# Graph attention and normalised adjacency: transposed copies of x and adjacency from the host, row sums by products with ones

## The edit

The host also passes `x.T` and `adj.T`. ScalarE casts a tile of `adj.T` straight into the mask MT, with the column sum accumulated on the way; the transposes of x and mask, the product with W_seq·a, the mask operation and the running column sum are gone. Scores are VectorE products and sums. Row sums of adjacency are products of ones with MT, four per tile into four banks, tile n - 6 behind sequence product n. Empty rows are found from them and filled in during head 0 (and taken out by exclusive or later). Maxima over partitions come by transpose instead of by GpSimd. The degrees are worked out after head 0. Shortened to what is spoken of:

```diff
+    for name in ('x', 'adj'):
+        a = _np.ascontiguousarray(_np.asarray(inputs[name]).T)
...
+            def load_adj(t):
+                if t >= NA:
+                    sp.wait_ge(adjb_done, t - NA + 1)
+                sp.dma_start(adj_f[:, t % NA, :], adj_t[t * P:(t + 1) * P, :]).then_inc(adj_in[t % NA], 16)
+
+            load_x(0)
+            for k in range(KC):
+                sp.dma_start(WS[:, k, :], w_seq[k * P:(k + 1) * P, :]).then_inc(wseq_in[k], 16)
...
-            gp.wait_ge(red_done, 2)
-            gp.partition_all_reduce(VC[:, :], red[:, :, :].rearrange("p e h -> p (e h)"), P, RMAX).then_inc(allred, 1)
...
+            def row_sum(t, k):
+                last = mm(pb[4 + k][:, :], ones[:, :], MT8[:, t, k * 512:(k + 1) * 512], start=(t == 0), stop=(t == NT - 1))
...
+            for n in range(NT):
+                seq_product(n)
+                if n >= 2:
+                    score_row(n - 2)
+                if n >= 6:
+                    row_sums(n - 6, n - 5)
+            score_row(NT - 2)
+            score_row(NT - 1)
+            row_sums(10, 11)
+            pe.wait_ge(red_done, 1)
+            pe.wait_ge(seq_sb, NT)
+            tr(pb[0][0:3 * H, 0:P], red[:, :], idf[:, :]).then_inc(red_ps, 1)
+            row_sums(11, 12)
+            pe.wait_ge(top_sb, 1)
+            mm(pb[1][:, 0:3 * H], TOPB[:, :], idf[0:3 * H, 0:3 * H], start=True, stop=True).then_inc(top_ps, 1)
+            pe.wait_ge(adjb_done, NT)
+            for k in range(KC):
+                for t in range(12, NT):
+                    row_sum(t, k)
...
+            def cast_adj(t):
+                sc.wait_ge(adj_in[t % NA], (t // NA) * 16 + 16)
+                A(MT8[:, t, :], adj_f[:, t % NA, :], ACT.Copy, saturate=False, accum_out=CS[:, t:t + 1]).then_inc(adjb_done, 1)
...
+            for n in range(NT):
+                move_seq(n)
+                if n % GT == 2 and n > GT:
+                    move_s1(n // GT - 1)
+                cast_adj(n)
+            move_s1(NT // GT - 1)
...
+            def scores(t):
+                seq_t = SEQ[:, t, :, 0:DH]
+                ve.wait_ge(seq_sb, t + 1)
+                V.tensor_reduce(VMT[:, t, :], seq_t, AX.X, ALU.max, apply_absolute_value=True).then_inc(vm_done, 1)
+                V.tensor_tensor(PRD, seq_t.unsqueeze(1).broadcast_to([P, 2, H, DH]),
+                                AV[:, :, :].unsqueeze(2).broadcast_to([P, 2, H, DH]), ALU.mult).then_inc(products_done, 1)
+                ve.wait_ge(products_done, t + 1)
+                V.tensor_reduce(TAB[:, 0:2, :, t], PRD, AX.X, ALU.add).then_inc(s_sb, 1)
...
+            def find_empty(k):
+                ve.wait_ge(row_ps, k + 1)
+                V.tensor_scalar(EMP[:, k * 512:(k + 1) * 512], pb[4 + k][:, :], 0.0, ONE8, ALU.is_equal, ALU.mult).then_inc(emp_sb, 1)
+
+            def fill_empty(j):
+                V.tensor_tensor(MT32[:, j, :], MT32[:, j, :], EMP32, ALU.bitwise_or).then_inc(mt_full, 1)
+
             low_operands(0)
+            for k in range(KC):
+                find_empty(k)
+            ve.wait_ge(emp_sb, KC)
+            fill_empty(0)
+            att_head(0)
```

More of the change, by code:

```diff
@@ L53, in gat_then_normalised_adjacency @@
     ACTZ = [j for j in range(NT) if j not in OWN]
+    NA = 4
+    GT = 4
     AT_EVAC, AT_HIGH, AT_LOW, AT_HID = 7, 8, 11, 13
@@ L74, in gat_then_normalised_adjacency @@
         RG = sb("RG", [P, 8192], f32)
-        adj_f = RG[:, 0:2 * N].rearrange("p (u n) -> p u n", u=2)
+        adj_f = RG[:, :].rearrange("p (u n) -> p u n", u=NA)
         G32 = RG[:, :].bitcast(i32).rearrange("p (s n) -> p s n", s=NG)
@@ L108, in gat_then_normalised_adjacency @@
         ND = RP[:, o:o + NT * DV].rearrange("p (t d) -> p t d", t=NT)
-        CSA = RP[:, PNB // 4:PNB // 4 + N // 2].bitcast(bf16)
+        XT = [m.rearrange("p (k i) -> p k i", k=KC)
+              for m in (RZ[:, 0:2048], RZ[:, 2048:4096], RZ[:, 6144:8192], RP[:, 0:2048])]
+        PRD = RP[:, 2048:3072].rearrange("p (e h d) -> p e h d", e=2, h=H)
         APN = RP[:, 0:2 * NT * P].rearrange("p (u t i) -> p u t i", u=2, t=NT)
@@ L123, in gat_then_normalised_adjacency @@
         mone = sb("mone", [P, 1], f32)
-        ones = sb("ones", [P, NT], bf16)
-        NEB = sb("NEB", [P, N], i8)
-        NEB32 = NEB[:, :].bitcast(i32)
+        ones = sb("ones", [P, P], bf16)
+        EMP = sb("EMP", [P, N], i8)
+        EMP32 = EMP[:, :].bitcast(i32)
+        ROWR = sb("ROWR", [1, N], f32)
         TAB = sb("TAB", [P, 5, H, NT], f32)
         S1, S2, EE, FF, RHO = (TAB[:, i] for i in range(5))
-        VC = sb("VC", [P, 2 * H], f32)
-        VM, C2 = VC[:, 0:H], VC[:, H:2 * H]
+        VC = sb("VC", [P, 3 * H], f32)
+        VM, C2, N2 = (VC[:, i * H:(i + 1) * H] for i in range(3))
         RV = sb("RV", [P, H], f32)
-        red = sb("red", [P, 2, H], f32)
+        red = sb("red", [P, 3 * H], f32)
+        TOPS = sb("TOPS", [3 * H, 1], f32)
+        TOPB = sb("TOPB", [3 * H, P], f32)
         WID = sb("WID", [P, 4], f32)
@@ L160, in gat_then_normalised_adjacency @@
         consts = sem("consts")
-        wseq_in = sem("wseq_in")
+        wseq_in = [sem(f"wseq_in{k}") for k in range(KC)]
         a_in = sem("a_in")
[L163 to L167, removed]
+        x_in = [sem(f"x_in{g}") for g in range(NT // GT)]
+        adj_in = [sem(f"adj_in{u}") for u in range(NA)]
         seq_ps = sem("seq_ps")
-        s_ps = sem("s_ps")
         seq_sb = sem("seq_sb")
+        products_done = sem("products_done")
         s_sb = sem("s_sb")
         adjb_done = sem("adjb_done")
[L173 to L179, removed]
+        row_ps = sem("row_ps")
+        rowr_sb = sem("rowr_sb")
+        emp_sb = sem("emp_sb")
+        rowc_ps = sem("rowc_ps")
+        mt_full = sem("mt_full")
         dve = sem("dve_step")
@@ L184, in gat_then_normalised_adjacency @@
         red_done = sem("red_done")
-        allred = sem("allred")
+        red_ps = sem("red_ps")
+        top_sb = sem("top_sb")
+        top_ps = sem("top_ps")
         seq_stored = sem("seq_stored")
-        spread_done = sem("spread_done")
         flag_ready = sem("flag_ready")
@@ L297, in _, with load_x @@
         def _(sp):
-            sp.dma_start(WS, w_seq.rearrange("(k p) d -> p k d", p=P)).then_inc(wseq_in, 16)
+            def load_x(g):
+                sp.dma_start(XT[g], x_t[:, g * GT * P:(g + 1) * GT * P].rearrange("(k p) i -> p k i", p=P)).then_inc(x_in[g], 16)
+            def load_adj(t):
[5 more added lines that the diff above has]
+                sp.dma_start(WS[:, k, :], w_seq[k * P:(k + 1) * P, :]).then_inc(wseq_in[k], 16)
             for i, a in enumerate((a1, a2)):
                 sp.dma_start(AV[:, i, :], a.rearrange("(o d) -> o d", o=1).broadcast_to([P, DH])).then_inc(a_in, 16)
[L302 to L317, removed]
+            load_adj(0)
+            load_x(1)
+            for t in range(1, NA):
+                load_adj(t)
+            load_x(2)
+            for t in range(NA, 2 * NA):
+                load_adj(t)
+            load_x(3)
+            for t in range(2 * NA, NT):
+                load_adj(t)
             sp.wait_ge(s1T_sb, KC)
             sp.dma_start(s1_rows[:, :], s1T).then_inc(s1_stored, 16)
-            sp.wait_ge(ne_sb, 1)
-            sp.dma_start(nonempty_row.rearrange("(t p) -> t p", p=P), NEr[:, :]).then_inc(ne_stored, 16)
             sp.wait_ge(s1_stored, 16)
@@ L431, in _ @@
                 prep(h)
[L432 to L435, removed]
             def rstd_of(t, u, ready, done):
@@ L462, in _ @@
             mm, tr = nc.tensor.matmul, nc.tensor.transpose
[L463 to L474, removed]
+            pe.wait_ge(consts, 5)
@@ L475, in seq_product @@
+            def seq_product(t):
+                pe.wait_ge(x_in[t // GT], 16)
+                if t >= 2:
                     pe.wait_ge(seq_sb, t - 1)
                 for k in range(KC):
-                    last = mm(pb[2 + u][:, :], xT[:, u, k * P:(k + 1) * P], WS[:, k, :], start=(k == 0), stop=(k == KC - 1))
+                    if t == 0:
+                        pe.wait_ge(wseq_in[k], 16)
+                    last = mm(pb[t % 2][:, :], XT[t // GT][:, k, (t % GT) * P:(t % GT + 1) * P], WS[:, k, :],
+                              start=(k == 0), stop=(k == KC - 1))
@@ L478, in seq_product @@
                 last.then_inc(seq_ps, 1)
[L479 to L520, removed]
-            pe.wait_ge(seq_sb, NT)
-            for t in range(NT):
[L523 to L526, removed]
@@ L529, in _, with score_row @@
[L529 to L532, removed]
+            def score_row(t):
+                g = t // GT
+                pe.wait_ge(s_sb, t + 1)
+                if g >= 2 and t % GT == 0:
+                    pe.wait_ge(s1T_sb, g - 1)
+                last = tr(pb[2 + g % 2][0:H, (t % GT) * P:(t % GT + 1) * P], S1[:, :, t], idf[:, :])
+                if t % GT == GT - 1:
+                    last.then_inc(s1T_ps, 1)
@@ new lines, in row_sum, with row_sums @@
+            def row_sum(t, k):
```

(187 more changed lines are left out.)

26 lines of the change are left out of this document (4 added, 22 removed).

## The computation

```python
seq = (x @ W_seq).reshape(N, 16, 32)
s1, s2 = einsum('nhd,d->hn', seq, a1), einsum('nhd,d->hn', seq, a2)
scores = leaky_relu(s1[:, :, None] + s2[:, None, :], 0.2)
attn = softmax(scores + (1 - adj)[None] * -65500.0, axis=-1)
hidden = einsum('hij,jhd->ihd', attn, seq).reshape(N, 512)
x = layernorm(x + elu(hidden @ W_out + b_out))
S = (adj + adj.T) * 0.5 + eye(N)
dinv = S.sum(1) ** -0.5                      # 0 where the sum is 0
x = layernorm(x + (adj @ (dinv[:, None] * S * dinv[None, :])) @ x)
```

## Baseline

| | before |
|---|---|
| time, median of 3 | 840.22 us (839.98 to 841.34) |
| profiled execution: its time; its span | 840.77 us; 839.0 us |
| mean granted clock of TensorE | 0.976 of full |
| TensorE products busy | 778.6 us, 93% of the span |
| VectorE busy | 641.7 us, 76% |
| ScalarE busy | 460.5 us, 55% |
| GpSimd busy | 104.4 us, 12% |
| moved by transfers | 71.85 MB |

### One profiled run, no edit

The page is one execution under the profiler, slowest core; times in us unless marked ns, Lnnn a source line. Parts: engine busy times, 40 slices in busy tenths (PEclk is TensorE's granted clock), DMA queues, the critical chain, the costliest instruction groups (busy, mean ns, idle before and its releaser), DMA issues.

```text
span 839.0 us, 31365 instructions
## 1 busy us (share of the span) xinstructions
PE 778.6 (93%) x14113; PEld 581.9 (69%) x14113; DVE 641.7 (76%) x927; ACT 460.5 (55%) x376; POOL 104.4 (12%) x98
## 2 busy tenths in 40 slices
PE   1999956999999999999999998998799999999996
PEld 0666636999999999999999998443234444444442
DVE  5677859999999999999999973799956666344444
ACT  2565639988898888888988880466421111100000
POOL 1000013111111110111111200144300000000000
PEclk9999987999999999999999999899879999999999
DMA  6456535111111011111101111421515553011110
GB/s 239 175 210 242 187 104 224 54 54 54 55 54 34 24 55 54 54 55 54 53 18 43 54 66 41 115 63 50 137 51 150 150 150 100 6 43 40 39 38 38
DMA packets 46502, 71.85 MB, mean 86 GB/s; under 512 B 1952, under 2 KB 34720, under 8 KB 42144
## 3 DMA queue, kind: packets, MB, share of 16 engines
q1 hardware_dynamic: 46384, 70.03, 25.1%
HBM read 61.37 MB, written 8.65 MB: 83 GB/s over the span
## 4 chain that ended last, share of the span: by engine, by line
PE 55%; issue 36%; POOL 4%; DVE 3%; DMA 1%; ACT 0%; POOLq 0%; SPq 0%; DVEq 0%; ACTq 0%
PE bank L556 15%; PE bank L555 15%; PE bank L553 14%; PE bank L477 7%; POOL RZ L444 2%; PE bank L496 2%; PE bank L484 2%; POOL rstd L440 2%; PE bank L469 1%; DMA AV<-in_L_gnn_a_dram 1%; DVE RZ L959 1%; DVE W L838 1%; DVE WA L840 1%; DMA RZ<-in_x_dram 0%; POOL RP L421 0%
## 5 line engine op out<-in xcount | busy, mean ns | idle before, releaser
L553 PE MATMUL bank<-RP,RG 128*128 128x66 f16 x4096 | 387.1, 193 | 16.8 <-DVE RG L970 16.8
L553 PEld LDWEIGHTS bank<-RP,RG 128*128 128x128 fp8e4 x4096 | 386.1, 98 | 19.4 <-issue 19.4
L556 PE MATMUL bank<-RP,MT 128*128 128x66 f16 x4096 | 387.1, 194 | 2.3 <-issue 2.3
L555 PE MATMUL bank<-RP,RG 128*128 128x66 f16 x4096 | 387.1, 195 | 0.0
L556 PEld LDWEIGHTS bank<-RP,MT 128*128 128x128 fp8e4 x4096 | 386.1, 98 | 0.0
L555 PEld LDWEIGHTS bank<-RP,RG 128*128 128x128 fp8e4 x4096 | 386.0, 97 | 0.0
L711 ACT ACTIVATE RZ<-RZ,TAB 128x2048 int8<-128x2048 f32 x160 | 306.0, 1988 | 5.8 <-DVE RG L970 4.8
L959 DVE TENSOR_SCALAR RZ<-RZ,TAB 128x2048 int8<-128x2048 f32 x96 | 133.0, 1385 | 0.0
L628 PE MATMUL bank<-RG,RP 128*128 128x512 f16 x512 | 116.4, 388 | 8.8 <-DVE RG L1102 7.5
L970 DVE TENSOR_TENSOR RG<-RZ,MT 128x512 int32<-128x512 int32 x160 | 121.1, 757 | 0.0
L628 PE MATMUL bank<-RZ,MT 128*128 128x512 f16 x512 | 110.7, 379 | 0.0
(11 more groups left out here) (112 smaller groups left out, 672.0 us busy)
## 6 DMA issues: line engine op xcount, KB each, us to landing
RG<-in_adj_dram SPq DMA_DIRECT2D x16, 1024.0 KB, 4.9
RZ<-s_rows_dram SPq DMA_DIRECT2D x16, 1024.0 KB, 4.9
RP<-in_adj_dram SPq DMA_DIRECT2D x16, 1024.0 KB, 5.9
RZ<-in_x_dram SPq DMA_DIRECT2D x32, 256.0 KB, 2.6
seq_copy_dram<-SEQ SPq DMA_DIRECT2D x1, 4224.0 KB, 18.3
out_dram<-W SPq DMA_DIRECT2D x16, 256.0 KB, 2.0
RZ<-in_L_gnn_W_seq_dram SPq DMA_DIRECT2D x1, 1024.0 KB, 5.3
RZ<-in_L_gnn_W_out_dram SPq DMA_DIRECT2D x1, 1024.0 KB, 5.5
```

Of the source, the lines that this page charges most:

```text
L553: mm(pb[bank][:, c:c + 2 * DV], step, high, start=(j == 0 and i % IB == 0), stop=(j == NT - 1), skip_group_check=True)
L555: mm(pb[bank][:, c:c + 2 * DV], step, low, start=False, stop=(j == NT - 1), skip_group_check=True)
L556: last = mm(pb[bank][:, c + DV:c + 3 * DV], mask, edge, start=False, stop=(j == NT - 1), skip_group_check=True)
```

## On the chip

Change in run time: -4.1%.

| | before | after |
|---|---|---|
| time, median | 840.1 us (4 runs, 839.85 to 841.34) | 806.6 us (4 runs, 804.86 to 806.98) |
| ratio, 95% interval | | 0.959 (0.958 to 0.961) |
| span of the profiled execution | 839.0 us | 805.1 us |
| TensorE, VectorE, ScalarE, GpSimd busy | 778.6, 641.7, 460.5, 104.4 us | 758.4, 618.0, 446.6, 96.4 us |
| mean granted clock of TensorE | 0.976 | 0.979 |

What follows compares the result with a forecast made beforehand. The prediction took TensorE to bound the kernel up to the first attention product and almost without a break through attention: 840.2 - 33 + 3, about 810 us, or 813 if GpSimd's gap stays; it said 811, range 804 to 820.

Steps and rivals of the forecast that it cites:

- TensorE bounds the prologue, and what it gains reaches the end: Up to the first attention product waits run through TensorE, then heads almost without break; first comparison 33 us earlier reaches the end.
- TensorE starts at about 7 us: Prologue: TensorE starts once the first x block and a quarter of the weights are in, 7 us instead of 18.83.
- Sequence products end at about 78 us: Prologue on TensorE: start, first product, 15 x 3.63, 10 x 0.9 for row sums and 1.6 end about 78 us, against 112.
- VectorE's products and sums are hidden but for the last tile: Prologue scores on VectorE: products and sums over 1,024 elements take 1.15 us each, adding time only at the last tile.
- GpSimd's gap of 3.24 us goes with the partition reduction: Between tables and GpSimd's first operand product: the 3.24 us gap should vanish with the reduction; if it stays, 813 us.
- The first comparison starts at about 97 us: Start of head 0 on VectorE: tables at about 88 us, then empty-row tests and a fill; 97 us, not 130.39.
- Fills give back 3 us in head 0: Head 0: 15 fills of 0.6 us bring VectorE to about 30 us, behind TensorE, ending the head some 3 us later.
- The transfers have room: Prologue transfers: 21 MB by 75 us is below the rate that bursts reached.
- Strongest way to the other side: the clock stays at its lower level, 846 us: Prologue rival: gaps keep TensorE's clock low, every sequence product costs 5.96 us, 35 us more; slower had chance 0.03.

## Looking back

### Why the prediction was right

The prediction was 811 us in a range of 804 to 820; the time is 806.6 us. The main cause of the measured outcome: TensorE bounded the prologue, and the change took it from 112 us to 74 us up to the end of the last sequence product, 12.0 us by an earlier start and 25.4 us by shorter tiles (5.77 us a tile before; 3.54 us, or 4.40 us with a row sum, after). Of these 37.4 us, 5.1 us were given back up to the end of attention (1.0 up to the first comparison, 0.8 from there to the first attention product, 3.3 in attention), and 1.5 us came from the layers behind it.

- **TensorE bounds the prologue, and what it gains reaches the end.** Right. With TensorE's first product put off by 12.2 us the changed kernel took 818.7 us, 12.1 more. With the row sums moved from between the sequence products to behind them, 7.7 us of TensorE work ahead of the last sequence product, it took 798.8 us, 7.8 less. With x transposed by the host as the only change, the kernel before took 827.4 us, 13.5 less, and its tile went from 5.77 to 5.19 us.
- **TensorE starts at about 7 us.** Right: 6.80 us. The first tile's sequence product was put at 6.0 us and took 6.8 us. In the kernel before, the trace shows weight loads of 0.34 us at TensorE's start against 0.19 us later, although the granted clock there is given as 1.00; the changed kernel shows the same. The Trainium skill (TensorE: Matmul & The Clock Gate, What's actually happening) says that TensorE runs at 1.2 GHz when it comes from idling and at 2.4 GHz once busy; the loads of 0.34 and 0.19 us agree with it, the clock row's 1.00 does not.
- **Sequence products end at about 78 us.** The step that was mis-sized: they end at 74.3 us, 3.8 us sooner. Later products were carried over at 3.63 us from the old tile, and take 3.43 us in the new one: 15 x 0.2 = 3.0 us. With the transposes of x alone gone from the old tile it was 3.49 us, so most of the 0.2 us went with them; the last 0.06 us was not tried by itself. Ten tiles' row sums at 0.9 us were counted, but only nine stand ahead of the last sequence product, and they took 0.86 us each: 1.3 us less. The first tile's 0.8 us works the other way.
- **VectorE's products and sums are hidden but for the last tile.** Right: 1.22 us each, and VectorE idled 28.9 us before its maxima in the prologue.
- **GpSimd's gap of 3.24 us goes with the partition reduction.** Right: 0.1 us were left; with the reduction put back the gap was 3.2 us again and the time 808.2 us, 1.6 more (the intervals of the two kernels overlap, so the 1.6 us are not certain). The gain is less than the gap because the transpose and the product that replace the reduction take 2.8 us from VectorE's last maximum to the tables' first step, against 0.7 us for the reduction. Of the 2.8 us, 0.9 us come from the granted clock, which was 0.50 there; with the fills left out it stayed at 1.00, and the same steps took 1.8 us.
- **The first comparison starts at about 97 us.** It starts at 94.0 us, early by the 3.8 us of the sequence products less 0.9 us at the lower clock. The four tests of 2.5 us took 2.40 us. But TensorE's first attention product waited for more than VectorE. ScalarE copied the row sums out (2.4 us) before it made the comparison of the head's first step, which ended at about 95.8 us, just ahead of the first "and". From GpSimd's first operand product to the first attention product it took 11.0 us, where it had taken 9.4, and still 10.9 us with the fills left out. The sum had only the 0.9 us more on VectorE and nothing for ScalarE, which left out 0.7 us.
- **Fills give back 3 us in head 0.** Right in size and in cause, not in place: attention takes 392.9 us instead of 389.7, and 390.0 us with the fills left out; that kernel took 803.9 us. The forecast had VectorE outlast TensorE in head 0, so that the head would end 3 us later. VectorE needed 27.8 us for it where it had needed 20.2; but TensorE's head 0 took 27.8 us, 1.5 more than before the change and 1.2 more than with the fills left out, and the rest was lost by the end of the fifth head. Why it was lost there stays open; VectorE was busy nearly all the time until then.
- **The transfers have room.** Right, but with less of it than the forecast let one think: 22.1 MB had been moved by 80 us (21 were counted), and the DMA engines moved 413 GB/s between 20 and 40 us at a busy share of 1.02. The Trainium skill (Perfetto Trace Analysis, Roofline) gives about 435 GB/s as the bound of a core's 16 DMA engines together; the 413 GB/s over 20 us agree with it, while 3 us of the same trace, 94 to 97 us, show 451 GB/s (at a busy share of 1.05, so a stretch this short is rough). That TensorE was still the limit is shown by the kernel with the row sums behind, whose last sequence product ended 8.1 us earlier at the same rate of transfer.
- **Strongest way to the other side: the clock stays at its lower level, 846 us.** It did not happen: from 10 to 60 us the granted clock was 1.00 and every tile's sequence products after the first tile took about 3.43 us; TensorE had no wait between them.

The layers behind attention took 316.9 us before and 315.4 us after, with the granted clock at its lower level for some 7 us less in them. Over the seven kernels traced that part takes 315.4 to 316.9 us with next to nothing in it changed, so the 1.5 us of the 33.9 are read as scatter and not as the change's work; what moves the clock's stretches was not tried.

### What to carry to other kernels

In a stage where one engine never idles, find out whether work on it can be had from elsewhere (here layout from the host, scores from VectorE), and add what must stay on it where it waits anyway: the kernel took 7.8 us more with the row sums between the products than with them behind. Before that, ask of the transfers how much closer they come to their limit, since a shorter stage moves the same bytes in less time. Deferred work such as the fills is paid where the engine that does it becomes the limit; count its steps in that stage, not its share of the whole. And follow every engine that the next stage's first step needs: here small copies on ScalarE, put ahead of its first comparison, held the start as much as the new work on VectorE did.

### What the runs showed of the hardware

- After a partition reduction on GpSimd its next ordinary operation started 3.2 us behind its release, in all three kernels that have the reduction (3.24, 3.10 and 3.2 us), with nothing that the profile shows to wait for; without the reduction it started 0.1 us behind.
- Four float32 products of 128x512 (eight records, L451) take 3.43 us in the changed kernel, also where row sums stand next to them; in the kernel before, among transposes of x and of the mask, the same four take 3.59 to 3.67 us, and 3.49 us with the transposes of x gone.
- The granted clock's row says 1.00 in the first microseconds of the first products, yet weight loads take 0.34 us there against 0.19 us later. In the changed kernel the slow loads last until 12.9 us, 6 us after the first product; with the start put off they last 3.3 us. No run here shows what sets this length.
- ScalarE's cast of a float32 tile straight to the 8-bit mask with its sum took 1.90 us, as the cast to bfloat16 did before (1,903 ns in both), so the narrower result neither cost nor saved time.
